# Post-norm attention and shifted feed-forward on eight cores: a new slot plan for mixing, row passes, the column groups and the last rows

**Trace summary.** One profiled execution on the slowest core, in us unless ns is written; L12 is line 12 of the kernel. 1 busy time (PEld: TensorE's weight loads), 2 busy tenths in 40 slices (PEclk: granted clock), 3 DMA queues, 4 the chain that ended last, 5 costly groups with the idle time before them and its releaser, 6 DMA issues.

```text
span 498.4 us, 10425 instructions; the slowest of 8 cores (490.4 to 498.4 us)
## 1 busy us (share of the span) xinstructions
PE 424.5 (85%) x2976; PEld 221.0 (44%) x3018; DVE 316.1 (63%) x792; ACT 331.9 (67%) x847; POOL 115.7 (23%) x297
## 2 busy tenths in 40 slices
PE   0878999689989888699799889998979989999990
PEld 0344444344444445464355345454335345464640
DVE  0046775355565667847887797997796897536321
ACT  1276879548585947685669579859669769455632
POOL 4222124022141214010123032132114033130303
PEclk9996999979989995989999999999999999999995
DMA  7999937948473758332157759766956849512112
GB/s 103 163 167 210 149 45 124 181 77 160 74 117 65 142 94 153 59 85 45 42 52 150 172 103 169 172 109 156 160 125 139 164 91 171 122 42 64 43 44 85
DMA packets 73864, 57.16 MB, mean 115 GB/s; under 512 B 59344, under 2 KB 60496, under 8 KB 73808
## 3 DMA queue, kind: packets, MB, share of 16 engines
q0 software_dynamic: 11600, 24.88, 31.9%
q1 hardware_dynamic: 62208, 31.61, 28.7%
HBM read 49.76 MB, written 8.39 MB: 117 GB/s over the span
## 4 chain that ended last, share of the span: by engine, by line
PE 55%; ACT 15%; issue 9%; DVE 9%; DMA 7%; POOL 2%; ACTq 0%; DVEq 0%; POOLq 0%; SPq 0%
PE pm L300 11%; PE pm L288 9%; PE pm L318 7%; PE pm L328 7%; PE po L353 6%; PE pm L310 5%; ACT p L392 5%; PE psc L243 4%; DVE nmax L537 4%; PE pm L267 3%; DMA zx<-xres 3%; DMA bufq<-wq 3%; ACT junk L473 2%; DVE zb L587 1%; ACT junk L490 1%
## 5 line engine op out<-in xcount | busy, mean ns | idle before, releaser
L392 ACT ACTIVATE p<-psc,nmax 128x320 bf16<-128x320 f32 x264 | 138.4, 538 | 93.8 <-DVE nmax L537 93.6
L537 DVE TENSOR_REDUCE nmax<-psc 128x2 f32<-128x640 f32 x132 | 108.0, 820 | 84.4 <-PE psc L249 84.0
L300 PE MATMUL pm<-w16o,ao 128*128 128x512 bf16 x262 | 65.9, 393 | 9.5 <-DVE zx L573 5.3
L549 DVE TENSOR_SCALAR p<-p,rall 128x320 bf16<-128x320 bf16 x264 | 62.6, 300 | 7.5 <-DVE rall L542 0.5
L288 PE MATMUL pm<-bufx,bufq 128*128 128x512 bf16 (+2 forms) x310 | 64.3, 353 | 2.6 <-issue 1.4
L310 PE MATMUL pm<-bufx,w16kf 128*128 128x256 bf16 x512 | 62.0, 277 | 2.7 <-ACT pt L406 1.6
L318 PE MATMUL pm<-w16r,bufx 128*128 128x512 bf16 x246 | 57.5, 379 | 3.9 <-ACT pt L406 1.6
L328 PE MATMUL pm<-w16vf,bufq 128*128 128x512 bf16 x247 | 58.1, 379 | 2.9 <-ACT pt L406 2.0
L392 ACT ACTIVATION_READ_ACCUMULATOR p<-psc,nmax 128x1 f32 x264 | 56.5, 214 | 0.0
L310 PEld LDWEIGHTS pm<-bufx,w16kf 128*128 128x128 bf16 x512 | 49.1, 99 | 14.1 <-issue 6.5
L243 PE MATMUL psc<-k,qy 64*128 64x320 bf16 x264 | 41.8, 314 | 11.9 <-ACT p L392 11.6
(11 more groups left out here) (75 smaller groups left out, 545.1 us busy)
## 6 DMA issues: line engine op xcount, KB each, us to landing
zx<-bo SPq DMA_DIRECT2D x17, 512.0 KB, 5.5
zx<-xres POOLq DMA_DIRECT2D x17, 512.0 KB, 6.0
out<-zb SPq DMA_DIRECT2D x16, 512.0 KB, 3.0
bufx<-xt POOLq DMA_DIRECT2D x16, 256.0 KB, 8.4
bufq<-wq POOLq DMA_DIRECT2D x4, 512.0 KB, 10.3
w16o<-wo POOLq DMA_DIRECT2D x8, 256.0 KB, 12.5
w16kf<-wkf POOLq DMA_DIRECT2D x8, 256.0 KB, 5.7
w16r<-wr POOLq DMA_DIRECT2D x8, 256.0 KB, 5.9
```

The lines of the kernel that those rows point to most:

```text
L300: mm = e.matmul(pm[:, bank, :], ao[:, a % 2, kc, :], w16o[:, kc, 512 * b:512 * b + 512], start=(kc == 0), stop=(kc == KC - 1))
L392: a = e.activation(p16[:, b % 2, j // 2, g, j % 2, :], psc[:, 2 * (n % 2) + g, 0:320], AF.Exp, bias=nmax[:, n % 4, g:g + 1], accum_out=sal ...
L537: e.tensor_reduce(nmax[:, n % 4, :], psc[:, 2 * (n % 2):2 * (n % 2) + 2, 0:320], mybir.AxisListType.X, ALU.max, negate=True).then_inc(s_mx, 1)
L549: t = e.tensor_scalar(part, part, rall[:, b % 2, r:r + 1], None, ALU.mult)
```

**Starting point.**

- time, median of 3 runs (lowest to highest): 502.43 us (499.56 to 543.57)
- the profiled execution: its own time, and span of its slowest core: 499.95 us, 498.4 us
- PE busy: 424.5 us (85%)
- ACT busy: 331.9 us (67%)
- DVE busy: 316.1 us (63%)
- POOL busy: 115.7 us (23%)
- chain that ended last, by engine: PE 55%, ACT 15%, issue 9%, DVE 9%, DMA 7%, POOL 2%
- the mixing of k (line 610), x64: 30.6 us, 479 ns each

**Computes.**

```python
q = (x @ Wq + bq)            # 16 heads of 64; k, v have 2 heads of 64
scores = einsum('bgrsd,bgswd->bgrsw', qg, k_win)      # window of 256 keys
probs = softmax(scores, axis=-1)
out = einsum('bgrsw,bgswd->bgrsd', probs, v_win)
x = layernorm(x + out @ Wo + bo)                      # "first sum", y
x_prev = concatenate([zeros, x[:, :-1, :]], axis=1)
xr = mu_r * x + (1 - mu_r) * x_prev                   # "mixing"
xk = mu_k * x + (1 - mu_k) * x_prev
r = sigmoid(xr @ W_r)
k_act = square(relu(xk @ W_k))
x = layernorm(x + r * (k_act @ W_v))                  # "second sum"
```

**Modification.** Five things change in the plan. (1) The first column group is 384 wide instead of 512 (its q matmuls 256 instead of 384 columns), the last is 448 instead of 320; the second group's units begin at slot 4 instead of 8, the third's at 22 instead of 24. (2) Each chunk's two mixing operations are split: one slot for the difference, four slots with two k operations each, then the r operations, two a slot and later one a slot. (3) The whole-row passes of ScalarE are put in the least loaded of two or three slots, by a count of the other work; the whole-row second sum of DVE is at a fixed slot. (4) The GpSimd chain computes the mean before the squares are there, and has fewer operations after them. (5) The last row tile is summed, squared, rescaled and stored in halves, one half's rescaling on DVE.

```diff
-XW = (512, 512, 512, 512, 320)
+XW = (384, 512, 512, 512, 448)
+XO = (0, 384, 896, 1408, 1920)
-QHI = (512, 512, 512, 512, 192)
-GSLOT = (None, 8, 24, 36, 48)
+QHI = (384, 512, 512, 512, 320)
+GSLOT = (None, 4, 22, 36, 48)
...
 def plan_rows():
+    load = [1.0 * (n + 1 < NP) for n in range(NSLOT + 8)]
+    for n in range(NSLOT):
+        for u in SLOT[n]:
+            load[n] += 0.5 * (UNITS[u][0] in BY_ACT)
+            load[n + 1] += 0.5 * (UNITS[u][0] == "k")
+    for b in range(NB):
+        load[4 * b + 8] += 0.5
-    def place(n):
-        while n in used and n < NP:
-            n += 1
-        used.add(n)
+    def place(first, reach):
+        n = min(range(first, first + reach), key=lambda m: load[m])
+        load[n] += 1.1
         return n
...
-        second = F0 + FP * (r // 2) + 11 + 2 * (r % 2)
+        second = F0 + FP * (r // 2) + 13 + r % 2
...
+            tail = tau in (0, NT - 1)
+            sq1.append(place(first, 1 if tail else 2))
+            y.append(place(sq1[-1] + 2, 1 if tail else 2))
...
+            tail = r >= 2 * NH - 2
+            sq2.append(place(max([second] + [m + 1 for m in sq2[-1:]]), 1 if tail else 3))
+            fin.append(place(max([sq2[-1] + 2] + [m + 1 for m in fin[-1:]]), 1 if tail else 3))
...
+def plan_mix():
+    slots = {}
+    for h in range(NH):
+        n = max(F0 + FP * h - 12, YOUT[2 * h + 2] + 3)
+        slots.setdefault(n, []).append(("d", h, 0))
+        for c in range(8):
+            slots.setdefault(n + 1 + c // 2, []).append(("k", h, c))
+            slots.setdefault(n + (5 + c // 2 if c < 4 else 3 + c), []).append(("r", h, c))
+    return slots
...
 def vector(e):
+            h, i = divmod(n - F0 - 12, FP)
+            if 0 <= h < NH - 1 and i in (0, 1):
+                second_sum(2 * h + i)
...
-            h, c = divmod(n - F0 + 10, FP)
-            if 0 <= h < NH and c < 8:
-                if c == 0:
-                    shift_diff(h)
-                mix(h, c)
+            for kind, h, c in MIX.get(n, ()):
+                if kind == "d":
+                    shift_diff(h)
+                elif kind == "k":
+                    mix_k(h, c)
+                else:
+                    mix_r(h, c)
...
+        r = 2 * NH - 1
+        e.wait_ge(s_ln2, r + 1)
+        e.tensor_scalar(zb[:, r % 2, 512:1024], zb[:, r % 2, 512:1024], st2[:, r % 2, 8:9], st2[:, r % 2, 9:10],
+                        ALU.mult, ALU.add).then_inc(s_oh, 1)
...
 def gpsimd(e):
-        def layer_norm(stat, two, masked, done):
+        def mean(stat, two):
             total = stat[:, 0:1]
             if two:
                 small(e.tensor_tensor(stat[:, 3:4], stat[:, 0:1], stat[:, 1:2], ALU.add))
                 total = stat[:, 3:4]
             small(e.tensor_scalar(stat[:, 4:5], total, -1.0 / D, 0.0, ALU.mult, ALU.add))
-            small(e.tensor_tensor(stat[:, 5:6], stat[:, 4:5], stat[:, 4:5], ALU.mult))
-            small(e.tensor_scalar(stat[:, 6:7], stat[:, 2:3], 1.0 / D, 1e-5, ALU.mult, ALU.add))
-            small(e.tensor_tensor(stat[:, 7:8], stat[:, 6:7], stat[:, 5:6], ALU.subtract))
+            small(e.tensor_scalar(stat[:, 5:6], stat[:, 4:5], stat[:, 4:5], 1e-5, ALU.mult, ALU.subtract))
+        def scale(stat, two, masked, done):
+            total = stat[:, 2:3]
+            if two:
+                small(e.tensor_tensor(stat[:, 6:7], stat[:, 2:3], stat[:, 11:12], ALU.add))
+                total = stat[:, 6:7]
+            small(e.tensor_scalar(stat[:, 7:8], total, 1.0 / D, stat[:, 5:6], ALU.mult, ALU.subtract))
...
-            if n - 6 in YOUT[:NT - 2]:
-                add_xres(YOUT.index(n - 6) + 2)
+            if n - 4 in YOUT[:NT - 2]:
+                add_xres(YOUT.index(n - 4) + 2)
```

More of the change, by code:

```diff
@@ L49, in plan_units @@
         us = [("K", g, 0), ("V", g, 0), ("W", g, 0), ("W", g, 1)] + [("q", g, dc) for dc in range(8)]
-        todo.update({n: [u] for n, u in zip(free, us)})
+        for n, u in zip(free, us):
+            todo.setdefault(n, []).append(u)
     ffn = [("k", j) for j in range(4)] + [(a, t, nh) for a in "rv" for t in range(2) for nh in range(2)]
@@ L76, in plan_rows @@
 def plan_rows():
-    used, sq1, y, sq2, fin = set(), [], [], [], []
-    def place(n):
-        while n in used and n < NP:
-            n += 1
-        used.add(n)
+    load = [1.0 * (n + 1 < NP) for n in range(NSLOT + 8)]
[8 more added lines that the diff above has]
+        load[n] += 1.1
         return n
+    sq1, y, sq2, fin = [], [], [], []
     tau = r = 0
@@ L88, in plan_rows @@
         first = 17 if tau == 0 else 8 * tau + 12
-        second = F0 + FP * (r // 2) + 11 + 2 * (r % 2)
+        second = F0 + FP * (r // 2) + 13 + r % 2
         if r == 2 * NH or (tau < NT and first <= second):
-            sq1.append(place(first))
-            y.append(place(sq1[-1] + 2))
+            tail = tau in (0, NT - 1)
+            sq1.append(place(first, 1 if tail else 2))
+            y.append(place(sq1[-1] + 2, 1 if tail else 2))
             tau += 1
         else:
-            sq2.append(place(second))
-            fin.append(place(sq2[-1] + 2))
+            tail = r >= 2 * NH - 2
+            sq2.append(place(max([second] + [m + 1 for m in sq2[-1:]]), 1 if tail else 3))
+            fin.append(place(max([sq2[-1] + 2] + [m + 1 for m in fin[-1:]]), 1 if tail else 3))
             r += 1
     return sq1, y, sq2, fin
+BY_ACT = "KVqkrT"
 SQ1, YOUT, SQ2, FIN = plan_rows()
+def plan_mix():
[7 more added lines that the diff above has]
+    return slots
+MIX = plan_mix()
 def plan_y():
@@ L108, in plan_y @@
         h = max(tau - 1, 0) // 2
-        free = F0 + FP * (h - 1) - 9 if h >= 1 else 0
+        free = max(F0 + FP * (h - 1) - 12, YOUT[2 * h] + 3) + 1 if h >= 1 else 0
         slots.setdefault(max(YOUT[tau] + 1, free), []).append(tau)
@@ L114 @@
 YT = plan_y()
-BY_ACT = "KVqkrT"
 ACT_COUNT, DVE_COUNT = [], []
@@ L218, in build_nc @@
     s_cst, s_mx, s_rc, s_nm = sem("s_cst"), sem("s_mx"), sem("s_rc"), sem("s_nm")
-    s_ed, s_z2, s_pc, s_d, s_mix = sem("s_ed"), sem("s_z2"), sem("s_pc"), sem("s_d"), sem("s_mix")
-    s_ka = sem("s_ka")
+    s_ed, s_z2, s_pc, s_d, s_xk = sem("s_ed"), sem("s_z2"), sem("s_pc"), sem("s_d"), sem("s_xk")
+    s_ka, s_oh, s_xr = sem("s_ka"), sem("s_oh"), sem("s_xr")
     s_ex, s_ea, s_ao, s_sq1 = sem("s_ex"), sem("s_ea"), sem("s_ao"), sem("s_sq1")
@@ L225, in build_nc, with group @@
     s_p, s_ln1, s_ln2 = sem("s_p"), sem("s_ln1"), sem("s_ln2")
+    def group(column):
+        return max(g for g in range(5) if XO[g] <= column)
     def key_group(b):
-        return min((64 * b + 319) // 512, 4)
+        return group(64 * b + 319)
     def value_group(b):
-        return min((b // 2 + 2 + b % 2) // 4, 4)
+        return group(min(128 * (b // 2 + 2 + b % 2), XC - 1))
     def tensor(e):
@@ L237, in qk @@
                 e.wait_ge(s_ea, ACT_COUNT[INDEX[("K", key_group(b), 0)]])
-            if b % 8 == 6 or b == 0:
-                e.wait_ge(s_ea, ACT_COUNT[INDEX[("q", (b + 2) // 8, 2 * j + 1)]])
+            if b == 0 or 64 * b + 128 in XO:
+                e.wait_ge(s_ea, ACT_COUNT[INDEX[("q", group(64 * b + 128), 2 * j + 1)]])
             if n >= 2:
@@ L272, in unit @@
                 for c in range(-(-XW[a] // 128)):
-                    lo = 512 * a + 64 - 64 * b + 128 * c
+                    lo = XO[a] + 64 - 64 * b + 128 * c
                     mm = e.transpose(pm16[:, bank, 128 * c:128 * c + 128], vt[:, lo:lo + 128], eye)
@@ L303, in unit @@
                 if b == 0:
-                    e.wait_ge(s_mix, 8 * a + 8)
+                    e.wait_ge(s_xk, 8 * a + 8)
                 if a == 0 and b == 0:
@@ L314, in unit @@
             elif kind == "r":
+                if a % 2 == 0 and b == 0:
+                    e.wait_ge(s_xr, 8 * (a // 2) + 8)
                 if a == 0 and b == 0:
@@ L411, in evac @@
                 if kind == "K":
-                    dst = k16[:, 512 * a:512 * a + XW[a]]
+                    dst = k16[:, XO[a]:XO[a] + XW[a]]
                 else:
-                    dst = vt[:, 64 + 512 * a:64 + 512 * a + XW[a]]
+                    dst = vt[:, 64 + XO[a]:64 + XO[a] + XW[a]]
                 bias = bk_s if kind == "K" else bv_s
@@ L418, in evac @@
                     e.activation(dst[:, 0:192], src[:, 0:192], AF.Identity, bias=edge[:, 0:1])
-                    e.activation(dst[:, 192:512], src[:, 192:512], AF.Identity,
+                    e.activation(dst[:, 192:384], src[:, 192:384], AF.Identity,
                                  bias=bias).then_inc(s_ea, 1)
                 elif a == 4:
-                    e.activation(dst[:, 0:192], src[:, 0:192], AF.Identity, bias=bias)
-                    e.activation(dst[:, 192:320], src[:, 192:320], AF.Identity,
+                    e.activation(dst[:, 0:320], src[:, 0:320], AF.Identity, bias=bias)
+                    e.activation(dst[:, 320:448], src[:, 320:448], AF.Identity,
                                  bias=edge[:, 1:2]).then_inc(s_ea, 1)
@@ L428, in evac @@
```

(85 more changed lines are left out.)

**Effect.** The edit saved 4.4% of the run time.

The changed kernel takes 479.03 us (median of 4 runs, 478.71 to 479.95) against 501.81 us for the kernel before. The ratio is 0.956, with a 95% interval of 0.9529 to 0.9591: about 22 us less, outside the predicted range. Some executions of a program on all eight cores are several per cent longer, with one half of the cores at a lower granted clock; ratios and intervals leave such executions out.

What follows compares the result with a forecast made beforehand. The prediction took the kernel as bound by TensorE, 85% busy, and by what leaves it idle. Start 2.5, middle 2 and end 2.3 us sum to 6.8 off 500 to 502, so about 494 us, range 486 to 500.5.

Steps and rivals of the forecast that it cites:

- The middle: From 60 to 480 us: mixing cleared of row sums and crowded ScalarE slots, counted 2 us, the least certain term.
- The step that failed: Middle: a long operation delays the next score step by at most its length, double buffering hides part; 2 us counted.
- some 45 us: TensorE's idle time from 60 to 480 us, of which the forecast counted 2 us as gain.
- The start: TensorE's wait for wq and the q units after it: narrower first column group, counted 2.5 us.
- earlier second piece of wq: Start: the narrower group brings this piece, awaited until 21.7 us, forward by about 1.5 us.
- shorter q matmuls: Start: a pair of q units takes about 1.8 us, not 2.72 and 2.71; slots 0 to 2 and before shrink about 3 us.
- The end: After the last matmul: halved row passes and fewer small GpSimd steps, counted 2.3 us.
- three halved operations: End: row sum, squares and rescaling of 1.23, 1.06 and 1.24 us, halves saving about 0.55 us of each.
- two fewer steps of GpSimd: End: two fewer small GpSimd steps save 0.7 us.
- The rival: Slot 4: second group's input not landed, TensorE stands still, moved mixing crowds evictions; 504 us, no separate chance given.

**Why the prediction was wrong.**

The forecast was 494 us from 500 to 502, with a range of 486 to 500.5; the kernel took 479.03 us. The direction was right and one term was far too small. Stage times in this section are medians over the eight cores of the profiled executions, between the row-maximum instructions of the score steps (there are 132, numbered from 0).

**The main cause of the gain is where the whole-row passes stand, and the second is the mixing.** With the slots of ScalarE's squares and rescalings and of VectorE's second sums put back, and all else of the change kept, the kernel took 501.25 us, a ratio of 1.0015 (0.9974 to 1.0057) to the kernel before. That overstates their part, because two waits were longer in that kernel than before the change: steps 26 to 29 took 18.4 us (13.1 before, 11.0 after), and the step from 130 to 131 took 7.4 us (3.0 before, 2.7 after). Between steps 50 and 128, where neither wait lies, the kernel took 238.8 us before and 228.7 after; with the row-pass slots put back 234.6, with the mixing slots put back 232.7. So of 10.1 us there the row passes carry 5.9 and the mixing 3.9. Then, from step 128 to the last matmul, another 3.0 us were gained (75.9 to 72.9), and with the second norm's row passes alone put back all of that was lost again (77.2). With the column groups put back the kernel took 481.58 us, so the new groups carry little.

**The middle: 2 us forecast, 16.0 us measured.** The prediction counted 2 us for the stretch from 60 to 480 us. From score step 0 to the last matmul the median core took 456.8 us before and 440.8 after (sums of the stages). The step that failed is: "A long operation delays the next score step by at most its own length, and double buffering hides part. I count 2 us". The bound in it held in the slot shown below; the part that buffering was to hide, and so the size, did not.

The timeline of the kernel before at score step 70, slowest core:

```profile
236.67 0.82 DVE L537 TENSOR_REDUCE nmax<-psc 128x2 f32<-128x640 f32 x1 [0.80 <-PE psc L249]
236.68 1.06 ACT L473 ACTIVATE junk<-zx 128x1024 bf16<-128x1024 f32 x1
...
237.72 0.71 ACT L406 ACTIVATE pt<-pm 128x640 bf16<-128x640 bf16 x1
...
238.57 1.89 PE L318 MATMUL pm<-w16r,bufx 128*128 128x512 bf16 x8 [1.62 <-ACT pt L406]
...
240.87 0.82 DVE L537 TENSOR_REDUCE nmax<-psc 128x2 f32<-128x640 f32 x1 [1.04 <-PE psc L249]
```

and of the kernel after at the same step:

```profile
224.96 0.82 DVE L575 TENSOR_REDUCE nmax<-psc 128x2 f32<-128x640 f32 x1 [0.80 <-PE psc L277]
224.97 0.71 ACT L436 ACTIVATE pt<-pm 128x640 bf16<-128x640 bf16 x1
...
225.82 1.89 PE L348 MATMUL pm<-w16r,bufx 128*128 128x512 bf16 x8 [0.59 <-ACT pt L436]
...
227.04 1.10 ACT L503 ACTIVATE junk<-zx 128x1024 bf16<-128x1024 f32 x1
...
228.12 0.82 DVE L575 TENSOR_REDUCE nmax<-psc 128x2 f32<-128x640 f32 x1
```

Before, the squares of a row tile (line 473) run ahead of the eviction of the transposed probabilities (line 406), and TensorE waits 1.62 us for the PSUM bank that this eviction frees. After, the squares stand one slot on, behind the exponentials, and TensorE waits 0.59 us. The same step takes 4.20 us before (236.67 to 240.87) and 3.16 after (224.96 to 228.12), a difference of 1.04 us for a pass of 1.06. The buffering hides next to nothing here, because all units share three banks of PSUM and the late one stops the next. It is not so in every slot: of the 81 steps from 50 to 131, 23 were over 0.5 us longer before than after and 17 over 0.5 us shorter, since the passes and the mixing now stand in other slots, and the net is 10.4 us. The prediction named the idle time that could go, "some 45 us" from 60 to 480 us (the busy times of the trace give 41.5 on the slowest core), and took 2 of it without looking at single slots.

A second thing was outside the prediction's mechanism: a wait that is no operation's length at all. Before, VectorE waited at score step 27 for the residual rows, which a load adds to the input of the first norm, on all eight cores, 2.5 to 6.3 us; after, on none. Steps 26 to 29 went from 13.1 to 11.0 us. The change moved this load two slots earlier and the rescaling of the second row tile one slot later, so that the transposition of that tile, 1.7 us ahead of the load before, is issued behind it. Over all eight profiled kernels the load landed after 6.2 to 8.4 us where it was issued at least 0.39 us ahead of the transposition (36 cores), and after 9.6 to 17.7 us where it was at least 0.18 us behind (23 cores). With all row-pass slots put back six cores waited 7.1 to 10.7 us. With the second tile's two passes alone one slot earlier the kernel took 481.45 to 493.21 us, and the wait came back on three cores, up to 8.6 us. With the mixing slots put back, which do not touch this place, it came on one core, 12.4 us. The order against the transposition is thus shown to go with the wait; the bias load, which SyncE issues right after the transposition, was not moved apart from it.

**The start: 2.5 us forecast.** The prediction counted an earlier second piece of wq and shorter q matmuls. The first score step came 1.8 us earlier on the median core, close to the 1.5 us counted for the earlier wq, though this stage differs by up to 0.9 us among kernels with the same groups. But the further gain counted for shorter q matmuls did not come: the first three score steps took 3.14, 3.24 and 3.44 us before and 3.21, 3.14 and 3.14 after (medians), since they go through row maximum, exponential and q evictions, not through the matmuls. And the second group's units, now from slot 4, lengthened steps 0 to 26 from 66.2 to 70.0 us, which the middle above includes. Between steps 29 and 50 the groups gave 3.2 us back (61.4 us with the groups put back, 58.2 with them). With the groups put back, the kernel was about 2 us slower, within the intervals.

**The end: 2.3 us forecast, 1.5 us measured** (13.0 to 11.5 us from the last matmul to the end, median core). The prediction counted about 0.55 us for each of three halved operations and 0.7 for two fewer steps of GpSimd. The halves of sum and squares saved 0.54 and 0.43 us. The rescaling went from 1.24 to 0.81 us, a saving of 0.43. From the end of the squares to the start of the rescaling it took 2.45 us instead of 2.89, so GpSimd gave 0.4 instead of 0.7. And from the end of ScalarE's rescaling to the end of the span it took 5.7 us instead of 5.3.

**The rival** was that TensorE would stand still at slot 4 for the second group's input, at 504 us. It did not: on the slowest core its K unit started at 34.84 us with no wait for a transfer. **The clock** rose on the eight cores from between 0.951 and 0.965 to between 0.975 and 0.984, but a higher clock alone gave no time here. With the column groups alone on the kernel before it was 0.964 to 0.982, and with all row-pass slots put back 0.970 to 0.987; both kernels took the time of the kernel before (ratios 0.9997 and 1.0015). What it adds beside the rest was not told apart.

What stays open: the parts do not add up singly, for they share waits, and the row plan was not run alone on the kernel before, so that it suffices without the new mixing is not shown. The first norm's passes, the GpSimd chain with fewer operations and the earlier residual loads were not tried apart either. And where single executions differ by 10 us, as with the second tile's passes moved, only one of them has a trace.

**What to carry to other kernels.**

In a kernel whose engines each run one fixed order, a whole-row pass of 1 us can cost nearly its length (1.04 of 1.06 us in the slot shown) where it stands ahead of the small eviction that frees the next PSUM bank. Before calling the cost hidden, look at single slots in the timeline and count how many are of this kind. Moving a pass also moves the transfers that hang on it: compare which transfer is issued first, for here a load of 512 KB landed after 6.2 to 8.4 us when it went ahead of a transposition, and after 9.6 to 17.7 behind it. And where the time is the slowest core's, look at every core: with the mixing slots put back, one core with a wait of 12.4 us had a span of 489.6 us beside seven of 477.7 to 482.3. When a part is put back to price it, check too that the mixture has no wait that neither parent has, as the one at step 130 here.

**What the runs showed of the hardware that had not been expected.**

A load that accumulates into memory, issued by GpSimd, landed after 6.2 to 8.4 us on the 36 cores, of 64 in eight kernels, where it was issued at least 0.39 us ahead of a transposing transfer of SyncE, and after 9.6 to 17.7 us on the 23 where the transposing transfer was at least 0.18 us ahead. Half a microsecond in the order of issue goes with up to 10 us in landing. And a higher granted clock did not show a gain: with all row-pass slots put back it was 0.970 to 0.987 at 501.25 us, against 0.975 to 0.984 at 479.03 us in the changed kernel.
